# Attention scores in 32-row tiles of the TensorE array, and the products with the values in one group per job

## The diff under test

Each head gets 32 rows of its own: 24 for the terms, 2 for the negated maximum in two parts, and 6 unused. The rows beside the terms are filled with ones in the keys and zeros in the queries. The four heads of a job therefore lie in four 32-row groups of the partitions. A scores matmul contracts over one head's rows alone (24 with queries on the partitions, 26 with keys on them), in that 32-row tile of the array, and the block-diagonal keys, their building on GpSimd and VectorE and the rows of ones on ScalarE are gone. One bank now holds one head's scores for both halves of the queries or keys. The scores of step s (job s with queries on the partitions, job s-2 with keys on them) go out in two groups of 8 matmuls, which alternate between the two kinds and between row tiles. In the first attention, a mask matmul over the whole array starts each bank of `query_major`. `weigh` runs once per job, in slot 1, with all 8 products.

```diff
-GR = HG * HR
+SR = 32
+MR = HR + 2
...
+PAIRS = ((0, 1), (2, 3))
+def key_major_head(slot):
+    return (slot + 2) % HG
...
-        if n:
-            for gp in range(2):
-                due("blocks", start, (-3, -1)[gp] if tight else (-8, -3)[gp], n, gp)
...
-        q_rows = [sb(f"q_rows{a}", [P, G, S], F32R) for a in range(3)]
-        k_rows = [sb(f"k_rows{a}", [GR, G, S]) for a in range(3)]
-        keys_bd = [sb(f"keys_blockdiag{a}", [P, G, HG, S], F32R) for a in range(3)]
+        q_tok = [sb(f"q_tok{a}", [P, TT, H * SR], F32R) for a in range(3)]
+        k_tok = [sb(f"k_tok{a}", [P, TT, H * SR], F32R) for a in range(2)]
+        q_rows = [sb(f"q_rows{a}", [P, G, S], F32R) for a in range(2)]
+        k_rows = [sb(f"k_rows{a}", [P, G, S], F32R) for a in range(3)]
+        q_max_rows = sb("q_max_rows", [P, 2, S], F32R)
...
-        probs = sb("probs", [P, 2, TT, HG, S])
+        probs = sb("probs", [P, 2, HG, TT, S])
...
-            def blocks(n, gp):
-                pool.wait_ge(act_bank_read, ACT_USE[("stacks", n, gp)] + 1)
-                for hh in range(HG):
-                    pool.tensor_scalar(keys_bd[n % 3][0:GR, 2 * gp:2 * gp + 2, hh, :],
-                                       k_rows[n % 3][:, 2 * gp:2 * gp + 2, :],
-                                       head_rows[0:GR, hh:hh + 1], 0.0, ALU.mult, ALU.add)\
-                        .then_inc(blocks_done, 1)
...
+            def pads(v, value):
+                pool.memset(stack(v)[:, :, :, HR:SR].bitcast(F32), value).then_inc(pads_done, 1)
...
+                    if slot == 3 and 0 <= s - 2 < JOBS and SEQ[(s - 2) // G][0] == 0:
+                        for kb in range(TT):
+                            window(s - 2, kb)
...
-            def first_max_rows(g):
-                dve.tensor_copy(keys_bd[0][GR:P, g, :, :],
-                                head_rows[GR:P, :].rearrange("p (h o) -> p h o", o=1)
-                                .to_broadcast([P - GR, HG, S])).then_inc(dve_consts, 1)
-            dve.wait_ge(consts, 6)
-            for g in range(G // 2):
-                first_max_rows(g)
-            dve.wait_ge(act_bank_read, ACT_USE[("stacks", 0, 0)] + 1)
-            for hh in range(HG):
-                dve.tensor_scalar(keys_bd[0][0:GR, 0:2, hh, :], k_rows[0][:, 0:2, :],
-                                  head_rows[0:GR, hh:hh + 1], None, ALU.mult).then_inc(first_blocks_done, 1)
...
-                dve.tensor_reduce(maxima[:, job % 2, j // 2, 2 * (j % 2):2 * (j % 2) + 2],
-                                  tile[:].rearrange("p (h k) -> p h k", k=S), AX.X, ALU.max)\
+                dve.tensor_reduce(maxima[:, job % 2, :, j],
+                                  tile[:].rearrange("p (t k) -> p t k", k=S), AX.X, ALU.max)\
                     .then_inc(dve_bank_read, 1)
...
+                n, g = divmod(job, G)
+                heads = stack(q_tok[n % 3])[:, :, HG * g:HG * (g + 1), :]
+                dve.tensor_scalar(heads[:, :, :, HR], maxima[:, job % 2], -1.0, None, ALU.mult)\
...
-            def max_rows(k, g):
-                act.wait_ge(consts, 6)
-                act.copy(keys_bd[k][GR:P, g, :, :],
-                         head_rows[GR:P, :].rearrange("p (h o) -> p h o", o=1).to_broadcast([P - GR, HG, S]))\
-                    .then_inc(max_rows_done, 1)
...
+                    if 0 <= s - 2 < JOBS and slot % 2 == 0:
+                        exps(s - 2, slot)
+                        exps(s - 2, slot + 1)
...
-                        small(q_rows[n % 3][GR:P, g, :], ("maxima", s - 1), rows=slice(GR, P))
+                        small(q_max_rows[:, (s - 1) % 2, :], ("maxima", s - 1))
...
+            def bound(job, pair):
+                if job == 0:
+                    pe.wait_ge(consts, 3)
+                for j in pair:
+                    pe.matmul(dve_bank(("scores", job, j))[:, P:3 * P], ident_b[:], mask[:],
+                              start=True, stop=False, skip_group_check=True)
+            def query_major(job, j, qt):
                 n, g = divmod(job, G)
-                qt, pr = divmod(j, 2)
-                if j == 0:
-                    pe.wait_ge(act_bank_read, ACT_USE[("stacks", n, 2 + g // 2)] + 1)
-                if qt == 0:
-                    if job < 2:
-                        pe.wait_ge(first_blocks_done, 2 * pr + 2)
-                    else:
-                        pe.wait_ge(blocks_done, 8 * n - 4 + 4 * (g // 2) + 2 * pr + 2)
-                tile = dve_bank(("scores", job, j))
-                ins = pe.matmul(tile[:], q_rows[n % 3][0:GR, g, qt * P:(qt + 1) * P],
-                                keys_bd[n % 3][0:GR, g, 2 * pr:2 * pr + 2, :], start=True, stop=True)
+                rows = slice(SR * j, SR * j + HR)
                 if SEQ[n][0] == 0:
-                    kt = 1 - qt
-                    tri = tile[:].rearrange("p (h k) -> p h k", k=S)[:, :, kt * P:(kt + 1) * P]
-                    ins = pe.matmul(tri, ident_b[:], (mask_above, mask_below)[qt][:],
-                                    start=False, stop=True, skip_group_check=True)
-                ins.then_inc(dve_bank_full, 1)
+                    tile = dve_banks[DVE_PLACE[("scores", job, j)][0]]
+                else:
+                    tile = dve_bank(("scores", job, j)) if qt == 0 else dve_banks[DVE_PLACE[("scores", job, j)][0]]
+                ins = pe.matmul(tile[:, qt * S:(qt + 1) * S], q_rows[n % 2][rows, g, qt * P:(qt + 1) * P],
+                                k_rows[n % 3][rows, g, :], start=SEQ[n][0] == 1, stop=True,
+                                skip_group_check=True)
+                if qt == TT - 1:
+                    ins.then_inc(dve_bank_full, 1)
             def turn_maxima(job):
+                n, g = divmod(job, G)
                 pe.wait_ge(maxima_low_done, job + 1)
                 tile = act_bank(("maxima", job))
                 for qt in range(TT):
                     ins = pe.transpose(tile[:, qt * P:(qt + 1) * P].bitcast(F32R),
-                                       minus_maxima_cols[:, job % 2, qt, :].bitcast(F32R), ident_r[:])
+                                       q_tok[n % 3][:, qt, g * P:(g + 1) * P], ident_r[:])
                 ins.then_inc(act_bank_full, 1)
...
-            def key_major(job, j):
+            def key_major(job, j, kb):
                 n, g = divmod(job, G)
-                kb, pr = divmod(j, 2)
-                if j == 0:
-                    pe.wait_ge(act_bank_read, ACT_USE[("maxima", job)] + 1)
-                tile = act_bank(("scores", job, j))
-                for i in range(2):
-                    ins = pe.matmul(tile[:, i * S:(i + 1) * S],
-                                    keys_bd[n % 3][:, g, 2 * pr + i, kb * P:(kb + 1) * P],
-                                    q_rows[n % 3][:, g, :], start=True, stop=True)
-                ins.then_inc(act_bank_full, 1)
-            def weigh(job, kb):
+                hh = key_major_head(j)
+                rows = slice(SR * hh, SR * hh + MR)
+                if kb == 0:
+                    tile = act_bank(("scores", job, j))
+                else:
+                    tile = act_banks[ACT_USE[("scores", job, j)] % ACT_BANKS]
+                ins = pe.matmul(tile[:, kb * S:(kb + 1) * S], k_rows[n % 3][rows, g, kb * P:(kb + 1) * P],
+                                q_max_rows[rows, job % 2, :], start=True, stop=True)
+                if kb == TT - 1:
+                    ins.then_inc(act_bank_full, 1)
+            def scores(s, pair):
+                query, key = s, s - 2
+                if query < JOBS:
+                    n, g = divmod(query, G)
+                    if pair[0] == 0:
+                        pe.wait_ge(act_bank_read, ACT_USE[("stacks", n, 2 + g // 2)] + 1)
+                    if SEQ[n][0] == 0:
+                        bound(query, pair)
+                if 0 <= key < JOBS and pair[0] == 0:
+                    pe.wait_ge(act_bank_read, ACT_USE[("maxima", key)] + 1)
+                for j in pair:
+                    for half in range(TT):
+                        if query < JOBS:
+                            query_major(query, j, half)
+                        if 0 <= key < JOBS:
+                            key_major(key, j, half)
+            def weigh(job):
                 n, g = divmod(job, G)
+                pe.wait_ge(act_bank_read, ACT_USE[("scores", job, HG - 1)] + 1)
                 if SEQ[n][0] == 0:
-                    pe.wait_ge(window_done, 2 * (FIRST_JOBS.index(job)) + kb + 1)
-                pe.wait_ge(act_bank_read, ACT_USE[("scores", job, 2 * kb + 1)] + 1)
-                if g == 0 and kb == 0:
+                    pe.wait_ge(window_done, 2 * (FIRST_JOBS.index(job) + 1))
+                if g == 0:
                     pe.wait_ge(values_done, n + 1)
                     if n < 3:
                         pe.wait_ge(values_clear, 2 * n + 2)
-                if g % 2 == 0 and kb == 0:
+                if g % 2 == 0:
                     single(heads_read, job // 2)
```

(133 more changed lines are left out.)

38 lines of the change are left out of this document (7 added, 31 removed).

## The program it belongs to

```python
x = x + sliding_window_attention(layernorm(x), ctx, ctx, w=128)   # keys farther than 128 tokens away are masked
src = layernorm(x)
q, k, v = src @ Wq + bq, src @ Wk + bk, src @ Wv + bv             # 16 heads, all 256 keys, scale 8 ** -0.5
h = layer_norm(src + softmax(q @ k.T * scale) @ v @ Wo + bo)      # with gain and bias
expert = floor(h @ router_w + router_b) % 4
ff = sum(where(expert == e, relu(h @ W1[e] + b1[e]) @ W2[e] + b2[e], 0) for e in range(4))
x = x + layer_norm(h + ff)                                        # with gain and bias
```

## The kernel as it stood

| | before |
|---|---|
| time, median of 3 runs | 245.85 us (245.59 to 247.26) |
| span of the profiled execution | 244.6 us |
| TensorE (PE) busy, share of the span | 221.8 us, 91% |
| weight loads (PEld) busy | 160.7 us, 66% |
| VectorE (DVE) busy | 178.6 us, 73% |
| ScalarE (ACT) busy | 166.4 us, 68% |
| GpSimd (POOL) busy | 98.9 us, 40% |
| chain that ended last, by engine | PE 73%, DVE 7%, issue 7%, DMA 4%, POOL 4%, SPq 3%, ACT 1% |

### Profiler output for the unedited kernel

How to read it: one execution, slowest core, us unless ns; L and a number is a source line. 1 busy time by engine, 2 the same in 40 slices (tenths; PEclk the granted TensorE clock), 3 DMA queues, 4 the chain that set the end, 5 groups by cost and what they waited for, 6 DMA issues and landing times.

```text
span 244.6 us, 4897 instructions
## 1 busy us (share of the span) xinstructions
PE 221.8 (91%) x1737; PEld 160.7 (66%) x1737; DVE 178.6 (73%) x478; ACT 166.4 (68%) x344; POOL 98.9 (40%) x155
## 2 busy tenths in 40 slices
PE   1495999999997999997969999999999999999991
PEld 1253566655664676564747777787778777999990
DVE  6989776899889999688997765558976261664314
ACT  6884689986985978795872566867675764445440
POOL 7736744945796666694480121541001010110101
PEclk9998699999999999999995999999999999999999
DMA  5377000000000000000000000000000000000000
GB/s 126 74 206 250 6 0 1 3 0 3 0 0 3 0 4 0 3 1 0 3 0 0 3 1 3 0 0 3 0 4 21 3 1 0 24 0 3 21 0 21
DMA packets 6394, 4.83 MB, mean 20 GB/s; under 512 B 594, under 2 KB 5346, under 8 KB 6372
## 3 DMA queue, kind: packets, MB, share of 16 engines
q1 hardware_dynamic: 5828, 4.27, 6.3%
q10 hardware_dynamic: 544, 0.26, 0.4%
HBM read 4.01 MB, written 0.52 MB: 19 GB/s over the span
## 4 chain that ended last, share of the span: by engine, by line
PE 73%; DVE 7%; issue 7%; DMA 4%; POOL 4%; SPq 3%; ACT 1%; POOLq 0%; DVEq 0%
PE HEADS L984 13%; PE dve_bank L938 13%; PE act_bank L965 12%; PE Y L1049 8%; DMA xb<-in_x 4%; PE dve_bank L1008 3%; PE act_bank L1022 3%; PE act_bank L1023 2%; PE act_bank L1024 2%; POOL keys_blockdiag L440 2%; PE Y L938 2%; PE dve_bank L944 2%; PE dve_bank L995 2%; PE act_bank L920 2%; DVE maxima L596 2%
## 5 line engine op out<-in xcount | busy, mean ns | idle before, releaser
L821 ACT ACTIVATE probs<-act_bank 128x512 f32<-128x512 f32 x128 | 76.2, 600 | 31.7 <-PE act_bank L965 30.5
L596 DVE TENSOR_REDUCE maxima<-dve_bank 128x2 f32<-128x512 f32 x105 | 70.5, 685 | 24.7 <-PE dve_bank L938 14.0
L965 PE MATMUL act_bank<-q_rows,keys_blockdiag 128*128 128x256 f32 x256 | 61.7, 323 | 0.0
L938 PE MATMUL dve_bank<-keys_blockdiag,q_rows 96*128 96x512 f32 x105 | 52.4, 502 | 1.8 <-DVE maxima L596 1.3
L419 POOL TENSOR_TENSOR rstd<-var_eps,half 128x2 f32<-128x2 f32 x16 | 11.8, 740 | 96.3 <-DVE var_eps L528 96.2
L965 PEld LDWEIGHTS act_bank<-q_rows,keys_blockdiag 128*128 128x128 f32 x256 | 43.3, 198 | 4.9 <-issue 0.8
L440 POOL TENSOR_SCALAR keys_blockdiag<-k_rows,head_rows 96x512 fp32r<-96x512 f32 x60 | 41.9, 718 | 2.5 <-ACT k_rows L810 2.5
L840 ACT ACTIVATE hid<-act_bank,b_cols 128x256 f32<-128x256 f32 x64 | 26.9, 471 | 22.3 <-PE act_bank L1024 21.6
L984 PE MATMUL HEADS<-probs,values 128*32 128x256 f32 x512 | 41.8, 399 | 0.0
L938 PEld LDWEIGHTS dve_bank<-keys_blockdiag,q_rows 96*128 96x128 f32 x105 | 21.0, 200 | 26.4 <-DVE maxima L596 9.0
L451 POOL TENSOR_SCALAR_AFFINE_SELECT probs<-probs 128x512 f32<-128x512 f32 x32 | 20.4, 639 | 25.9 <-ACT probs L821 25.9
(11 more groups left out here) (122 smaller groups left out, 351.0 us busy)
## 6 DMA issues: line engine op xcount, KB each, us to landing
w<-in_L_ffn_W SPq DMA_DIRECT2D x1, 1024.0 KB
cb<-in_ctx SPq DMA_DIRECT2D x4, 128.0 KB, 5.8
out<-x SPq DMA_DIRECT2D x4, 128.0 KB, 1.8
xb<-in_x ACTq DMA_DIRECT2D x2, 128.0 KB, 3.2
xb<-in_x SPq DMA_DIRECT2D x2, 128.0 KB, 9.3
g_b<-in_L_ffn_ln_g SPq DMA_DIRECT2D x2, 64.0 KB, 6.5
be_b<-in_L_ffn_ln_b SPq DMA_DIRECT2D x2, 64.0 KB, 6.5
wqkv<-in_L_ffn_Wq SPq DMA_DIRECT2D x1, 64.0 KB, 3.0
```

The source lines that it names most:

```text
L596: dve.tensor_reduce(maxima[:, job % 2, j // 2, 2 * (j % 2):2 * (j % 2) + 2], tile[:].rearrange("p (h k) -> p h k", k=S), AX.X, ALU.max)\
L821: act.activation(probs[:, job % 2, j // 2, 2 * (j % 2):2 * (j % 2) + 2, :], tile[:].rearrange("p (h q) -> p h q", q=S), ACT.Exp, scale=SCA ...
L938: ins = pe.matmul(tile[:], q_rows[n % 3][0:GR, g, qt * P:(qt + 1) * P], keys_bd[n % 3][0:GR, g, 2 * pr:2 * pr + 2, :], start=True, stop=True)
L965: ins = pe.matmul(tile[:, i * S:(i + 1) * S], keys_bd[n % 3][:, g, 2 * pr + i, kb * P:(kb + 1) * P], q_rows[n % 3][:, g, :], start=True, s ...
```

## Expected

TensorE was taken to bound the kernel where the change acts, the pace then falling to ScalarE and VectorE. Credits of 7, 6 and 4 us less 2 for bank waits gave 245.85 - 15 = 231 us, range 216 to 247.

## Timing with the edit

Run time went up by 5.8%.

The changed kernel takes 260.59 us (median of 4 runs, 260.0 to 262.91) where the kernel before takes 245.93: a ratio of 1.058, 95% interval 1.053 to 1.063. It is slower by 14.7 us, outside the range and on the other side of the forecast. Some executions of a kernel are some per cent longer than its fastest; the ratios leave these out, while medians and ranges are over all executions.

A forecast was written before the change was run, and what follows sets the result against it.

The forecast's parts named there:

- TensorE bounds the kernel before: Where the change acts: TensorE busy 34.08 of 35 us from 40 to 75 us, all 35 from 145 to 180.
- The 3.16 us per job: TensorE's present time per job for query-major and key-major matmuls, masks and turn, from 1.58 us per half job.
- Row tiles overlap at least by twos: Scores matmuls: 16 per job in 1.4 us; with masks, turn and tile-shape changes 2.4 us in all.
- One group of products saves 0.1 to 0.2 us per job: Products with the values: one group instead of two saves TensorE another 0.1 to 0.2 us.
- The pace then falls to ScalarE and VectorE: They keep nearly all their work, 88% and 87% busy early on, so TensorE's saving is only partly credited.
- 17 of the 28 us saved on TensorE as credit: Of 0.9 us per job over 32 jobs: 7 us first attention, 6 later expert stages, 4 vanished key blocks.
- the vanished key blocks: Block-diagonal keys no longer built: 4 us credited, their GpSimd work put at 4% of the chain.
- gives back 2 us: Pairs of scores that need a free bank on both sides lose 2 us of the gain.
- The slower way: Row tiles run singly, 16 loads at 198 ns, 0.75 us more per job: about 257 us; slower by over 1%, 0.14.
- The sum, 231 us: Whole kernel: 245.85 - 15 = 231 us; faster by over 1% given 0.79.

## Looking back

### Why the prediction was wrong

**The main cause.** The change lost 14.7 us because TensorE, with its new order of work, was granted 1.2 instead of 2.4 GHz for about 75 us of the profiled span, where the kernel before had 14 (a mean clock of 0.857 over 261.2 us against 0.971 over 244.6, with 1.00 for 2.4 GHz). One run shows it: with 6 useless matmuls per step put into the place where TensorE waits for ScalarE, and every other instruction as in the changed kernel, the mean clock was 0.981 and the time 241.6 us instead of 260.6. An estimate of the size: 75 us at half clock fell to 9, and with TensorE on 57% of the chain, 66 x 0.57 / 2 = 19 us, against 19.0 measured. That it fits so well is in part chance, since two other executions of the changed kernel, with a clock of 0.904, took 260.0 and 260.85 us, and for them the same estimate is 12 us.

**The order of work has its own part.** The one group of products stands between the two score pairs of a step. Behind the second pair TensorE has little to do, and stands until ScalarE has taken both exponentials and copied the turned maxima: its matmuls stood still for this 19.8 us in 22 places, up to 1.7 us each. Moved behind the second pair, the whole group fills that wait: 232.8 us, 0.951 of the kernel before, clock 0.962. Cut in two groups with the second there, the kernel took 247.5 us, and 242.9 to 243.9 in its three shortest executions, with clocks of 0.915 to 0.925: as fast as the kernel before, at a clock little above the 0.904 at which the changed kernel took 260.0. So, as far as these runs go, the loss needed both, half the clock and the whole group between the pairs: filling the wait brought back the first and splitting the group undid the second, and either gave back all of the loss.

**What lowered the clock.** Filling the wait raised it: it was 0.65 to 0.68 from 75 to 145 us, and 0.95 to 1.00 once the useless matmuls stood there. The Trainium skill, TensorE: Matmul & The Clock Gate, section HAM oscillation — how this bites in real kernels, describes a kernel whose waits for data between chunks of matmuls let the clock fall, so that every chunk starts at the lower clock. The trace of the changed kernel agrees in part: the wait here is for ScalarE, and the clock went back and forth between its two levels (0.50 from 68 to 70 us, 1.00 from 72 to 76, 0.50 from 78 to 84). But waits are not all of it. With each slot's scores done by themselves instead of in pairs, TensorE was busy 35.00 of 35 us from 110 to 145 us in the profiled execution, and the clock stayed at 0.50.

Point by point:

- *TensorE bounds the kernel before.* Right as far as the trace of before goes: 34.08 of 35 us busy at the full clock. The 3.16 us per job, half a job doubled, count the one turn of the maxima twice, 0.12 us (103.96 to 104.08).
- *Row tiles overlap at least by twos, 16 matmuls in 1.4 us per job.* The overlap was right, and too careful: they overlap by fours, 0.88 us per job at the full clock.
- *One group of products saves 0.1 to 0.2 us per job.* Right for the work: 1.00 us instead of 1.14. The forecast did not ask where the group stands, and moving it was worth 27.8 us.
- *The pace then falls to ScalarE and VectorE, which leaves 17 of the 28 us saved on TensorE as credit.* This is the step that failed: instead of 17 us gained, 14.7 were lost. It took for granted that TensorE, once it waits, still does its pieces at the price of the full clock. VectorE and ScalarE did not set the pace either: from 75 to 110 us they were busy 24.62 and 20.58 of 35 us. Less work on TensorE turned into waits, the clock fell to half for about 75 us, and the chain still ran through TensorE (57% of it), with pieces nearly twice as long there: 1.87 us instead of 1.00 for the products. Within the credit, 4 us were put down to the vanished key blocks, with 4% of the chain for their GpSimd work; 4% is all of GpSimd's, and the key blocks are 2%.
- *Score matmuls sent out in pairs of heads must wait for free banks, which gives back 2 us.* The masks' waits for VectorE to free a bank are about that, 1.7 and 0.7 us. The wait that grew is another, for ScalarE's copy of the turned maxima, from 7.0 to 25.0 us on the weight loads; the forecast had no term for it, nor for the clock.
- *The slower way: row tiles one after another, 257 us.* The number came close by chance; the mechanism did not occur, as four tiles started within 0.01 us.
- *The sum, 231 us.* With the wait filled by the group itself the kernel takes 232.8. That does not show the sum right for the full clock, since the group's place was changed too; that the numbers are close may be luck.

**What stays open.** The useless matmuls cost something themselves, 9.7 us of that kernel's chain, and the mean clocks leave out the start of the span, so the clock's share and that of the group's place cannot be parted to the microsecond. What besides waits keeps the clock at half is not known: no run changed the row tiles and left the waits alone. Doing each slot's scores by themselves gave 278.8 us, and 271.8 and 273.0 in executions with clocks of 0.901 and 0.920, so its loss is not one of the mean clock; half the overlap between row tiles costs more than that, an estimated 27 us, but was not tested by itself.

### What to carry to other kernels

When a change makes the busiest engine's work cheaper, ask what that engine will do with the time: if it waits once per step, its remaining pieces may run at half the clock, as here, and those on the chain are then to be priced at that clock. Look for the wait in the new order of instructions and move real work into it; here one constant, the slot of the products, made the difference between 1.058 and 0.951 of the old time. Where clock and order are both suspects, add useless work exactly in the wait, and look in the chain how much of it stands outside: 12 matmuls per step, which took 28 us of the chain, gave 257.3 us, and 6 in the wait, with 9.7 us of the chain, 241.6. Look at more than one execution, too: the changed kernel's clock was 0.857 to 0.904 at nearly the same time.

### What the runs showed of the hardware

Four matmuls in four 32-row tiles, each with its own 128-column weight load and into a bank of its own, started within 0.01 us, and the next work started 0.44 us after a group of 8 began; a forecast by twos was too careful. Adding 180 matmuls of no use took 19.0 us off a kernel of 260.6 us, with the mean granted clock going from 0.857 to 0.981.

A busy TensorE is not always granted its full clock: with the scores done slot by slot it was busy 35.00 of 35 us from 110 to 145 us at 0.50. And the clock column is not to be trusted at the start of a span: it read 1.00 until about 26 us in the changed kernel, where the products at 23.99 us took 1.94 us, and until about 39 us with the products moved behind the second pair, where those at 36.91 us took 1.94 us as well, against 1.07 at the full clock.
